# A four-layer graph network on one core: the node pass between two edge passes is taken out

## The chip, the cores and the metric

One NeuronCore of a Trainium2 chip runs the whole program. Its engines are TensorE (PE in the rows; PEld is its weight load), VectorE (DVE), ScalarE (ACT), GpSimd (POOL) and SyncE (SP), which here only issues DMAs. Each engine runs its own list of instructions in order and waits at an instruction until the semaphores that it names have reached their counts. The metric is the device time of one execution in microseconds; lower is better.

## The reference

Four graph layers follow one another on 10,000 nodes of 512 features and 5,000 edges. Each ends in a layer norm of x plus the layer's output. The change touches the first one, a graph convolution that is applied twice (`h @ W1` to 256 features, sums over edges, bias, ReLU, the sums again, then `W2`):

```
def _gcn_conv(x, W, b, src, dst, w, n_nodes):
    h = x @ W
    deg = jax.ops.segment_sum(w, dst, num_segments=n_nodes)
    dinv = jnp.where(deg > 0, jax.lax.rsqrt(deg), 0.0)
    norm = dinv[src] * w * dinv[dst]
    out = jax.ops.segment_sum(h[src] * norm[:, None], dst, num_segments=n_nodes)
    return out + b
...
x = _gcn_conv(node_features, W1, b1, src, dst, w, N)
x = jax.nn.relu(x)
x = _gcn_conv(x, W2, b2, src, dst, w, N)
nrm = jnp.linalg.norm(x, axis=-1, keepdims=True)
return x / jnp.maximum(nrm, EPS)
...
x = _layernorm(x + _L0_gnn_ref(x, edge_index, edge_weight, L0_gnn_W1, L0_gnn_b1, L0_gnn_W2, L0_gnn_b2), axis=-1)
```

The list of edges contains a self loop of weight 1 for every node. The kernel never handles these as edges: a node's own row is added to its sum.

## The kernel before, in words

A first block, `prepare`, sorts the edges by receiver, computes the degrees, mixes the weights of the second layer and writes h = dinv · (x @ W1), 256 columns a node, to the DRAM table `X.h`. Then `layers_block` runs ten passes in the order of `PASSES` (L749). A pass whose name begins with E works on the sorted edges, 128 in a tile, 40 tiles (E3 and E4: 42). One that begins with N works on the nodes, 128 in a tile, 79 tiles. The passes around the change:

- **E1**: GpSimd gathers the sender rows of one tile from `X.h` by an indirect DMA; ScalarE multiplies each row by its edge weight; TensorE turns the tile; VectorE runs a scan along the sorted edges, so that the last edge of each receiver holds the receiver's sum; TensorE turns it back; ScalarE copies it out and SP stores it to the table `r1`, a row an edge.
- **N2**: for each tile of nodes SP loads the nodes' own rows of `X.h` and GpSimd gathers, from `r1`, the row of each node's last edge. VectorE adds the two, scales by dinv and adds b1, applies ReLU and scales again (L1726, L1733, L1739). SP stores the result to the table `g`.
- **E2**: as E1, from `g` to `r2`.
- **N3**: SP loads the rows of `g`, GpSimd gathers from `r2`, VectorE adds them. TensorE turns the tile and multiplies by W2; VectorE scales and adds b2 (`gcn_out`), ScalarE sums the squares, GpSimd takes the inverse root, VectorE scales and adds the residual x (`normalise`), then come the layer norm, the store of x1, the turning of x1 and its product with the next layer's root weights, which is stored to `a1`.

Before E2 and N3 the engines wait until the table that they read is stored.

Within a pass each engine runs a list of stages, each with a lag. In round j a stage of lag l works on tile j − l:

```
    for j in range(head):
        for l, stage in stages:
            if j >= l:
                stage(Step(j - l))
```

`pipelined` writes out the first rounds and runs the others in a loop of four rounds. `unrolled` writes out all. SP's round of N3 is `(0, load), (0, load_residual), (7, store), (10, store_root)`, in this order. Tiles of loaded rows (`xin`), gathered rows (`agg`), residual rows (`res`) and outgoing rows (`outs`) have four buffers each, all parts of the one tensor `rows`. So SP's `load` of tile j waits for `summed` of tile j − 4, `load_residual` of tile j for `y_ready` of tile j − 4 (which `normalise` raises), `store` of tile j − 7 for `finished` (ScalarE's `norm_out`), and `store_root` of tile j − 10 for `root_copied` (ScalarE's `root_copy`). VectorE's `normalise` has lag 3 and ScalarE's `norm_out` and `root_copy` lags 6 and 9 in the kernel before.

The weights reach the chip through two staging buffers (`staged`). ScalarE splits off their high part and VectorE the low part; for N2 and E2 that stands ahead of those passes' rounds.

E3 and E4, later, add their sums to a table with an indirect DMA that accumulates (`scatter`, L1225): GpSimd issues it, and each waits until the one two before it has landed.

Of the kernel before, what the change touches and what calls it, by code (L numbers as in the profile page):

```python
# [7 lines left out]
N, EDGES, DM, DH = 10000, 5000, 512, 256  # L8
HEADS, DK = 8, 64
# [26 lines left out]
def prepare(nc, persist, src, dst, edge_type, edge_weight, mixed_w, att, basis, x, W1, h_rows):  # L36
# [14 lines left out]
    with ctx:  # L51
# [81 lines left out]
        row_tiles = low_bc[:, 0:3072].bitcast(F32)  # L133
# [26 lines left out]
        W1_loaded = sem("W1_loaded")  # L160
# [243 lines left out]
        def _(act):  # L404
# [240 lines left out]
        def _(sp):  # L645
# [5 lines left out]

            view = [basis[layer].rearrange("b (s i) o -> (b s) (i o)", s=QUARTERS) for layer in range(2)]
# [25 lines left out]
            for c in range(NODE_STEPS):  # L678
                load_x(c + 4)
                for k in range(mixes_by(c - 1), mixes_by(c)):  # L680
                    load_bases(k + 2)

# [37 lines left out]
def pipelined(eng, n, *stages):  # L720
# [4 lines left out]
    head = lag + 4 + (n - lag) % 4  # L725
# [23 lines left out]
PASSES = {"E1": D_TILES, "N2": NODE_STEPS, "E2": D_TILES, "N3": NODE_STEPS,  # L749
# [5 lines left out]
GATHERS = ("N2", "N3", "N7")  # L755
GATHERED = ("E1", "E2", "E3", "E4", "E5", "E7")
LOADED = tuple(p for p in PASSES if p not in GATHERED)
SCATTERED = ("E3", "E4", "E5")
# [55 lines left out]
def layers_block(nc, P, x, out, par, drams):  # L814
# [4 lines left out]
    with ctx:  # L819
# [65 lines left out]
        summed = Tally(sem("summed"), ("N2", "N3"))  # L885
        product = Tally(sem("product"), TRANSPOSED, credit=2)
        evacuated = Tally(sem("evacuated"), TRANSPOSED, credit=2)
        added = Tally(sem("added"), ("N2",))
# [10 lines left out]
        finished = Tally(sem("finished"), ("N2", "N3", "N5", "E5", "N7"), credit=4)  # L899
# [61 lines left out]
        def relation(l, r):  # L961
# [4 lines left out]
                   ("N2", 0, relation(0, 0), 4, DM, None), ("N2", 2, square(par.root1), 4, DM, None),  # L966
                   ("E2", 1, relation(0, 1), 4, DM, None),
# [9 lines left out]

        def staging(n):
            k, width = WEIGHTS[n][3:5]
            return staged[:, n % 2, 0:k * width].rearrange("p (k n) -> p k n", k=k)  # L980
# [5 lines left out]
        WEIGHTS_USED = {"E1": 0, "E2": 0, "N3": 3, "E3": 4, "E4": 6, "N5": 7, "E5": 10,  # L986
# [4 lines left out]

        def load_weights(sp, p):

# [8 lines left out]
        def split_weights_high(act, p):  # L1002
            for n, (_, place, _, k, width, after) in weights_before(p):
# [8 lines left out]
        def split_weights_low(dve, p):  # L1012
            for n, (_, place, _, k, width, after) in weights_before(p):
# [7 lines left out]
        XIN_USED = {"E1": scaled, "N2": summed, "E2": scaled, "N3": summed, "E3": scaled,  # L1021
# [4 lines left out]
        AGG_USED = {"N2": summed, "N3": summed, "N5": plain_done, "E5": out_set, "N7": silued}  # L1026
# [4 lines left out]
        STORES = {"E1": X.r1, "N2": X.g, "E2": X.r2, "N3": X.x1, "E3": X.a1, "E4": X.x1,  # L1031
                  "N5": X.x2, "E5": X.x3, "E7": X.r6, "N7": out}
        LOADS = {"N2": X.h, "N3": X.g, "N5": X.a1, "N7": X.x3}

        STORE_LAG = {p: {"N5": 8, "N7": 9}.get(p, 7) for p in PASSES}
        WIDTH = {p: DH if p in ("E1", "N2", "E2") else DM for p in PASSES}
        IN_WIDTH = {p: DH if p in ("E1", "N2", "E2", "N3") else DM for p in PASSES}
# [8 lines left out]
        def _(sp):  # L1046
            for p, n in PASSES.items():
                edge = p[0] == "E"
                if p in ("E1", "E3"):
                    reader = "E3" if p == "E1" else "E4"  # L1050
# [10 lines left out]
                if p in LOADS:  # L1061
# [3 lines left out]
                    if p != "N2":  # L1065

                        maker = {"N3": "N2", "N5": "E3", "N7": "E5"}[p]
                        wait_all(sp, (scattered if p in ("N5", "N7") else stored).through(maker))
# [50 lines left out]
                elif p in RESIDUAL:  # L1119
# [5 lines left out]
                    if p == "N3":  # L1125
                        pipelined(sp, n, (0, load), (0, load_residual), (7, store), (10, store_root))
# [4 lines left out]
                elif p == "N2":  # L1131
# [4 lines left out]
                    pipelined(sp, n, (0, load), (STORE_LAG[p], store))  # L1136
# [11 lines left out]
        def _(pool):  # L1148
# [9 lines left out]
            nc.gpsimd.memset(agg[:, :, 0:DH], 0.0).then_inc(agg_cleared, 1)  # L1158
# [9 lines left out]
            for p, n in PASSES.items():  # L1168
                src_pass = {"N2": "E1", "E2": "N2", "N3": "E2", "E3": "N3", "E4": "E3",
# [17 lines left out]
                if p == "N2":  # L1187
# [4 lines left out]
                def gathers(step, p=p, source=source, edge=edge):  # L1192
# [10 lines left out]
                    width = DH if p in ("N2", "N3") else DM  # L1203
# [4 lines left out]
                def scatter(step, p=p):  # L1208
# [9 lines left out]
                    table = STORES[p]  # L1218
                    if p == "E5":
# [42 lines left out]
                if p in GATHERED:  # L1262
                    if p == "E5":
# [5 lines left out]
                elif p == "N2":  # L1269
                    unrolled(n, (0, gathers))  # L1270
# [9 lines left out]
        def _(pe):  # L1280
# [23 lines left out]
            for p, n in PASSES.items():  # L1304
# [63 lines left out]
                def root_dense(step):  # L1368
                    s2 = step.c % 2
                    pe.wait_ge(x1_split, step.number(1))  # L1370
                    pe.wait_ge(root_set, step.number(1))
                    multiply(pM[:, 2 + s2, :], rT_hi[:, s2, :], rT_lo[:, s2, :], *weights_at(2, DM), 4, DM, False).then_inc(root_done, 1)
# [63 lines left out]
                if p in ("E1", "E2"):  # L1436
                    pipelined(pe, n, (0, turn), (1, turn_back))
# [15 lines left out]
        def _(act):  # L1453
# [3 lines left out]
            for p, n in PASSES.items():  # L1457
# [45 lines left out]
                def scale_edge(step, p=p):  # L1503

                    s = step.c % 4
                    wait(act, xin_in(p).done(p, step))
                    if step.c >= 4:
                        wait(act, transposed.free(p, step, 4))
                    width = IN_WIDTH[p]
# [5 lines left out]
                    else:  # L1515
# [4 lines left out]
                        .then_inc(scaled.sem, 1)  # L1520

# [135 lines left out]
        def _(dve):  # L1657
            for p, n in PASSES.items():
                split_weights_low(dve, p)
                if p == "N2":  # L1660
# [50 lines left out]

                def sum_rows(step, p=p):

                    s = step.c % 4
# [317 lines left out]
```

## Time and profile before

| | |
|---|---|
| median of 3 runs | 2741.88 us (2739.15 to 2746.36) |
| profiled execution, its own time | 2735.48 us |
| its span, first to last instruction | 2733.7 us |
| granted TensorE clock, mean | 0.901 |
| busy: PE, DVE, ACT, POOL | 83%, 67%, 49%, 45% |
| HBM traffic over the span | 196 GB/s |

The span is what the trace covers; the device time has a little around it. In the rows a clock of 1.00 is 2.4 GHz and 0.50 is 1.2 GHz. The passes are recognised in the trace by the line of code and the tables that the instructions name: `rows_h` is `X.h`, `rows_r` is `r1` or `r2`, `rows_g` is `g`, `rows` any of the four buffered tiles.

### The profile page before, as it was taken

Reading aid. Unit: us, or ns where it says so; the run is one execution under the profiler, and the core shown is the slowest. Engines: PE = TensorE matmul, PEld = TensorE weight load, DVE = VectorE, ACT = ScalarE, POOL = GpSimd, SP = SyncE. Lnnn points to the kernel's source line nnn. Section 1 sums busy time; section 2 is a strip of 40 time slices with the busy share of each in tenths; the row PEclk is TensorE's granted clock in tenths of the full one; section 3 lists DMA queues with packets and bytes.
Section 4 is the critical chain, followed back from the end, with each engine's and each line's share of the span. In section 5 each row is a group of like instructions: output and inputs, shape, how many; then the busy total and the mean of one; then the engine's idle time right before and its main releaser. Section 6 shows DMA issues by size and latency. Waiting matters only on the chain. (4 is left out here: it accounts for less than half of the span.)

```text
span 2733.7 us, 47184 instructions
## 1 busy us (share of the span) xinstructions
PE 2281.6 (83%) x11336; PEld 1773.1 (65%) x11336; DVE 1824.0 (67%) x4355; ACT 1339.1 (49%) x2521; POOL 1226.3 (45%) x1418
## 2 busy tenths in 40 slices
PE   5678977600799999898896999599999996999997
PEld 2355645300478888686785777478888885777886
DVE  7348120567577777686785777568788786667887
ACT  0123223500567777664554777544444453336776
POOL 3001111666655555386783778712322222325665
PEclk9799889555599999999898999799999998999999
DMA  7999698776666666588786899712222221547887
GB/s 215 229 243 269 174 281 230 218 213 209 183 185 200 204 198 198 176 156 146 139 155 191 297 301 302 259 39 82 87 78 82 87 77 52 160 143 249 276 268 227
DMA packets 274289, 511.22 MB, mean 187 GB/s; under 512 B 39653, under 2 KB 103081, under 8 KB 265880
## 3 DMA queue, kind: packets, MB, share of 16 engines
q1 hardware_dynamic: 215832, 377.24, 45.1%
q0 software_dynamic: 53712, 127.31, 19.5%
q10 hardware_dynamic: 4656, 5.64, 0.8%
q8 instruction: 36, 0.59, 0.1%
q14 instruction: 53, 0.43, 0.1%
HBM read 353.79 MB, written 183.18 MB: 196 GB/s over the span
## 5 line engine op out<-in xcount | busy, mean ns | idle before, releaser
L1297 PE MATMUL pM<-w_hi,xT_hi 128*128 128x512 f32 (+1 forms) x1606 | 669.9, 417 | 17.3 <-DVE xT_lo L1675 8.8
L1300 PE MATMUL pM<-w_hi,xT_lo 128*128 128x512 f32 (+1 forms) x1606 | 635.4, 396 | 0.0
L1299 PE MATMUL pM<-w_lo,xT_hi 128*128 128x512 f32 (+1 forms) x1606 | 633.1, 394 | 0.0
L1297 PEld LDWEIGHTS pM<-w_hi,xT_hi 128*128 128x128 f32 x1606 | 306.1, 191 | 86.6 <-issue 19.2
L1300 PEld LDWEIGHTS pM<-w_hi,xT_lo 128*128 128x128 f32 x1606 | 305.0, 190 | 68.4
L1299 PEld LDWEIGHTS pM<-w_lo,xT_hi 128*128 128x128 f32 x1606 | 307.1, 191 | 52.6
L1242 POOL TENSOR_TENSOR rstd<-ve,half 128x1 f32<-128x1 f32 x277 | 200.0, 722 | 293.2 <-DVE ve L1772 292.7
L1162 POOL DMA_INDIRECT rows<-rows_r,last_D x237 | 259.7, 1096 | 115.1 <-issue 43.8
L1285 PE MATMUL pT<-ident,y 128*128 128x128 f32 x496 | 107.7, 336 | 210.3 <-ACT y L1518 209.3
L1285 PEld LDWEIGHTS pT<-ident,y 128*128 128x128 f32 x496 | 66.6, 165 | 251.3 <-issue 200.1
L1285 PE MATMUL pT<-ident,rows 128*128 128x128 f32 x1112 | 163.7, 277 | 66.7 <-DMA rows<-rows_x,receivers 26.3
L1469 ACT ACTIVATE xT_hi<-pT 128x512 fp32r<-128x512 f32 (+1 forms) x237 | 123.6, 522 | 193.6 <-PE pT L1285 193.6
L472 POOL DMA_DIRECT2D rows_h<-low_bc x79 | 42.9, 543 | 356.3 <-ACT low_bc L442 356.3
L1285 PEld LDWEIGHTS pT<-ident,rows 128*128 128x128 f32 x1112 | 137.9, 144 | 93.3 <-issue 68.2
L1560 ACT ACTIVATE rows<-y,nb,rstd 128x512 f32<-128x512 f32 x237 | 190.3, 803 | 2.1 <-DVE nb L1778 2.1
L1297 PE MATMUL pM<-w_hi,rT_hi 128*128 128x512 f32 x476 | 190.3, 400 | 0.0
L1300 PE MATMUL pM<-w_hi,rT_lo 128*128 128x512 f32 x476 | 186.2, 391 | 0.0
L1299 PE MATMUL pM<-w_lo,rT_hi 128*128 128x512 f32 x476 | 185.6, 390 | 0.0
L1705 DVE TENSOR_TENSOR_SCAN scan<-same_run_D,scan,pT 128x128 f32<-128x128 f32 (+1 forms) x312 | 128.6, 464 | 82.2 <-PE pT L1285 81.1
L1469 ACT ACTIVATE xT_hi<-scan 128x512 fp32r<-128x512 f32 x124 | 78.3, 632 | 198.6 <-PE pM L1300 167.7
L529 PE MATMUL ps_h<-W_sb,xT 128*128 128x256 f32 x632 | 161.0, 401 | 2.8 <-ACT low_bc L442 2.8
L1761 DVE BATCH_NORM_STATS2 stats<-y 128x6 f32<-128x512 f32 x237 | 163.1, 688 | 0.2
(326 smaller groups left out, 4899.7 us busy)
## 6 DMA issues: line engine op xcount, KB each, us to landing
bases<-in_L_gnn_basis_dram SPq DMA_DIRECT2D x64, 960.0 KB, 10.3
rows_x<-rows SPq DMA_DIRECT2D x237, 256.0 KB, 3.2
rows<-rows_x SPq DMA_DIRECT2D x237, 256.0 KB, 4.3
low_bc<-in_x_dram SPq DMA_DIRECT2D x79, 256.0 KB, 10.3
rows<-in_x_dram SPq DMA_DIRECT2D x79, 256.0 KB, 2.8
rows_a<-rows SPq DMA_DIRECT2D x79, 256.0 KB, 2.7
rows<-rows_a SPq DMA_DIRECT2D x79, 256.0 KB, 4.1
out_dram<-rows SPq DMA_DIRECT2D x79, 256.0 KB, 4.1
```

Of the source, the lines that this page charges most:

```text
L472: pool.dma_start(rows_of(h_rows, c), h_tiles[:, c % 4, :]).then_inc(h_stored[c % 4], 16)
L529: last = nc.tensor.matmul(ps_h[:, 0:DH], xT[:, c % 2, k * 128:(k + 1) * 128], W1_sb[:, k, :], start=k == 0, stop=k == DM // 128 - 1)
L1162: pool.indirect_dma_start(out=tile[:, ring.slot(p, step), 0:width], out_offset=None, in_=source, in_offset=bass.IndirectOffsetOnAxis(ap=ta ...
L1242: nc.gpsimd.tensor_tensor(rstd[:, s:s + 1], ve[:, s:s + 1], half[:, 0:1], ALU.pow).then_inc(rstd_ready.sem, 1)
L1285: last = nc.tensor.transpose(pT[:, s, k * 128:(k + 1) * 128], tile[:, k * 128:(k + 1) * 128], P.ident[:, :])
L1297: nc.tensor.matmul(dst[:, 0:width], hi[:, at], high_w(k), start=begin and k == 0, stop=False, skip_group_check=not begin)
L1299: nc.tensor.matmul(dst[:, 0:width], hi[:, at], low_w(k), start=False, stop=False, skip_group_check=not begin)
L1300: last = nc.tensor.matmul(dst[:, 0:width], lo[:, at], high_w(k), start=False, stop=k == k_tiles - 1, skip_group_check=not begin)
L1469: nc.scalar.activation(xT_hi[:, s2, 0:width], source, ACT.Relu if p == "N5" else ACT.Copy).then_inc(high.sem, 1)
L1560: nc.scalar.activation(outs[:, stored.slot(p, step), :], y[:, s, :], ACT.Identity, scale=rstd[:, s:s + 1], bias=nb[:, s:s + 1]).then_inc(f ...
L1705: last = nc.vector.tensor_tensor_scan(scan[:, s2, k * 128:(k + 1) * 128], side.same_run[:, bass.ds(step.number(0, 128), 128)], pT[:, s2, k ...
L1761: nc.vector.bn_stats(stats[:, s, :], tile).then_inc(bn_done.sem, 1)
```

## The change

The pass N2 and the tables `g` and `r1` go. `X.h` becomes 272 columns wide: 256 of h and 16 times the node's dinv (a second activation in `scale_h`), and has 256 spare rows. E1's sums stay on the chip: ScalarE copies each tile into a place of its own (`hold_row`), 30 in the buffers `agg`, `agg2`, `res` and `outs` and 10 in `staged`. When the last gather has landed, GpSimd adds them to the rows of `X.h`, 40 accumulating scatters with 16 zero columns for the dinv, each waiting for the one two before it. Bias, ReLU and the second scaling are applied wherever a row is read: in E2 per gathered edge row (`bias_rows` on VectorE, `relu_rows` on ScalarE), in N3 per loaded node row. VectorE's and ScalarE's stages of N3 behind the sum get one more lag; SP's, TensorE's and GpSimd's keep theirs. The three weights that N2 and E2 had split are loaded in E2 and split in pieces within the first rounds of N3, where SP also issues the loads of the next three weights. The clearing of `agg` moves from the start of E1 to the start of N3.

```diff
@@ scale_h (prepare)
-                nc.scalar.activation(h_tiles[:, c % 4, :], ps_h[:, 0:DH], ACT.Copy, scale=P.dinv[:, c:c + 1]).then_inc(h_scaled, 1)
+                nc.scalar.activation(h_tiles[:, c % 4, DH:DX], P.dinv[:, c:c + 1].broadcast_to([128, DX - DH]), ACT.Copy)
+                nc.scalar.activation(h_tiles[:, c % 4, 0:DH], ps_h[:, 0:DH], ACT.Copy, scale=P.dinv[:, c:c + 1]).then_inc(h_scaled, 1)
@@
-PASSES = {"E1": D_TILES, "N2": NODE_STEPS, "E2": D_TILES, "N3": NODE_STEPS,
+PASSES = {"E1": D_TILES, "E2": D_TILES, "N3": NODE_STEPS,
@@ load_weights
+            if p == "E2":
+                wait_all(sp, scattered.through("E1"))
+                sp.wait_ge(w_low, 1)
+                for n in (1, 2):
+                    sp.dma_start(staging(n), WEIGHTS[n][2]).then_inc(w_loaded[n % 2], 16)
+                return
@@ SP, N3
-                        pipelined(sp, n, (0, load), (0, load_residual), (7, store), (10, store_root))
+                        pipelined(sp, n, (0, load), (0, load_residual), (7, store), (10, store_root),
+                                  (0, lambda step: load_next(sp, step)), least=32)
@@ scatter (GpSimd)
+                    if p == "E1":
+                        pool.indirect_dma_start(
+                            out=table, out_offset=bass.IndirectOffsetOnAxis(ap=P.scatter_D[:, step.c:step.c + 1], axis=0),
+                            in_=held_row(step), in_offset=None,
+                            bounds_check=table.shape[0] - 1, oob_is_err=True, compute_op=ALU.add).then_inc(scattered.sem(p, step), 16)
+                        return
@@ GpSimd, E1
+                    if p == "E1":
+                        unrolled(n, (0, gathers))
+                        wait_all(pool, gathered.through("E1"))
+                        pool.wait_ge(r1_cleared, 2)
+                        unrolled(n, (0, scatter))
@@ ScalarE
+                def hold_row(step, p=p):
+                    wait(act, product.done(p, step))
+                    act.wait_ge(r1_cleared, 2)
+                    nc.scalar.activation(held_row(step)[:, 0:DH], pM[:, step.c % 2, 0:DH], ACT.Copy).then_inc(evacuated.sem, 1)
...
-                if p in ("E1", "E2"):
-                    pipelined(act, n, (0, scale_edge), (2, copy_out))
+                if p == "E1":
+                    unrolled(n, (0, scale_edge), (2, hold_row))
+                elif p == "E2":
+                    wait_all(act, scattered.through("E1"))
+                    pipelined(act, n, (0, relu_rows), (0, scale_edge), (4, copy_out))
...
-                    pipelined(act, n, (6, norm_out), (0, take_high), (7, take_x1_high), (2, sum_squares), (9, root_copy), (7, set_root))
+                    pipelined(act, n, (7, norm_out), (0, relu_rows), (1, take_high), (8, take_x1_high), (3, sum_squares), (10, root_copy),
+                              (8, set_root), (0, lambda step: split_piece_high(act, step)), least=20)
@@ VectorE
+                def bias_rows(step, p=p):
+                    wait(dve, xin_in(p).done(p, step))
+                    tile = xin[:, xin_in(p).slot(p, step), :]
+                    scale = tile[:, DH:DH + 1] if p == "E2" else col(P.dinv, step)
+                    nc.vector.scalar_tensor_tensor(tile[:, 0:DH], tile[:, 0:DH], scale, b1[:, :], ALU.mult, ALU.add)\
+                        .then_inc(biased.sem, 1)
...
-                elif p == "N2":
-                    pipelined(dve, n, (0, sum_rows), (1, scale_rows), (2, relu_scaled))
+                elif p == "E2":
+                    pipelined(dve, n, (0, bias_rows), (2, run_sums))
...
-                    pipelined(dve, n, (4, statistics), (0, sum_rows), (4, variance), (1, take_low), (4, add_epsilon),
-                              (2, gcn_out), (3, normalise), (5, shift), (7, take_x1_low))
+                    pipelined(dve, n, (5, statistics), (0, bias_rows), (1, sum_rows), (5, variance), (2, take_low), (5, add_epsilon),
+                              (3, gcn_out), (4, normalise), (6, shift), (8, take_x1_low),
+                              (0, lambda step: split_piece_low(dve, step)), least=24)
```

GpSimd from E1 to the next pass, in the kernel before. `gather_D` is the list of senders, `last_D` the list of each node's last edge; the names in brackets are the semaphores that an instruction waits for.

```order
L1162 DMA rows<-rows_h,gather_D 128x256 x4
L1162 DMA rows<-rows_h,gather_D 128x256 [waits scaled] x36
L1162 DMA rows<-rows_r,last_D 128x256 [waits stored3,stored2,agg_cleared,stored1,stored0]
L1162 DMA rows<-rows_r,last_D 128x256 x3
L1162 DMA rows<-rows_r,last_D 128x256 [waits summed] x75
L1162 DMA rows<-rows_g,gather_D 128x256 [waits stored3,stored2,summed,stored1,stored0]
```

And in the changed kernel:

```order
L1226 DMA rows<-rows_h,gather_D 128x272 x4
L1226 DMA rows<-rows_h,gather_D 128x272 [waits scaled] x36
L1285 DMA rows_h<-rows,scatter_D 10256x272 [waits gathered3,r1_cleared,gathered2,evacuated,gathered1,gathered0]
L1285 DMA rows_h<-rows,scatter_D 10256x272 [waits evacuated]
L1285 DMA rows_h<-rows,scatter_D 10256x272 [waits scattered0,evacuated]
L1285 DMA rows_h<-rows,scatter_D 10256x272 [waits scattered1,evacuated]
```

Between the gathers of E1 and those of E2, 79 gathers have gone and 40 scatters have come, each from the third on behind the landing of the one two before it.

One round of VectorE in N3 before; `loaded` is the load by SP, `y<-y,rn,rows` is `normalise`:

```order
L1761 BN_STATS stats<-y 128x6 [waits y_ready]
L1726 SCALAR_TENSOR_TENSOR scan<-rows,has_edge 128x256 [waits transposed,agg_in3,loaded3]
L1767 BN_AGGR mv<-stats 128x2 [waits bn_done]
L1678 TENSOR_TENSOR xT_lo<-pT,xT_hi 128x256 [waits high]
L1772 TENSOR_SCALAR ve<-mv 128x1 [waits mean_ready]
L1746 SCALAR_TENSOR_TENSOR y<-pM,dinv,b 128x512 [waits finished,product]
L1754 SCALAR_TENSOR_TENSOR y<-y,rn,rows 128x512 [waits res_in1,inv_norm]
L1778 SCALAR_TENSOR_TENSOR nb<-mv,rstd 128x1 [waits rstd_ready]
L1685 TENSOR_TENSOR rT_lo<-pM,rT_hi 128x512 [waits x1_high]
```

And in the changed kernel; `rows<-rows,dinv,b` is `bias_rows`:

```order
L1853 BN_STATS stats<-y 128x6 [waits y_ready]
L1821 SCALAR_TENSOR_TENSOR rows<-rows,dinv,b 128x256 [waits loaded2]
L1831 SCALAR_TENSOR_TENSOR scan<-rows,has_edge 128x256 [waits transposed,agg_in1,relued]
L1859 BN_AGGR mv<-stats 128x2 [waits bn_done]
L1782 TENSOR_TENSOR xT_lo<-pT,xT_hi 128x256 [waits high]
L1864 TENSOR_SCALAR ve<-mv 128x1 [waits mean_ready]
L1838 SCALAR_TENSOR_TENSOR y<-pM,dinv,b 128x512 [waits finished,product]
L1846 SCALAR_TENSOR_TENSOR y<-y,rn,rows 128x512 [waits res_in2,inv_norm]
L1870 SCALAR_TENSOR_TENSOR nb<-mv,rstd 128x1 [waits rstd_ready]
L1789 TENSOR_TENSOR rT_lo<-pM,rT_hi 128x512 [waits x1_high]
```

The wait for the load has moved from the sum to the new first computation of the round, and everything behind it is one tile older than before: `normalise` works on tile j − 4 where it worked on j − 3.

One round of SP in the changed N3, and the first row of the next round:

```order
L1138 DMA rows<-rows_h 128x272 [waits summed]
L1149 DMA rows<-in_x_dram 128x512 [waits y_ready]
L1158 DMA rows_x<-rows 128x512 [waits finished]
L1153 DMA rows_a<-rows 128x512 [waits root_copied]
L1138 DMA rows<-rows_h 128x272 [waits summed]
```

The order of SP's round is the same as before, with the table `rows_h` in the place of `rows_g`; its waits are for tiles j − 4, j − 4, j − 7 and j − 10, as before.

## Rows read from the trace of the kernel before

**Rows 1.** E1, N2, E2, N3: length; PE, PEld, DVE, ACT, POOL busy; PEclk; DMA share; GB/s.

```profile
481.10:549.50 68.40, 46.82 (x160) 25.31 (x160) 36.09 (x82) 37.57 (x83) 41.11 (x41) 0.50 0.73 221
549.50:680.00 130.50, 0.00 (x0) 0.00 (x0) 94.35 (x240) 2.75 (x2) 89.55 (x80) 0.50 0.71 211
680.00:745.00 65.00, 49.59 (x164) 26.33 (x164) 33.94 (x80) 33.55 (x80) 40.35 (x41) 0.50 0.63 185
745.00:1128.00 383.00, 372.84 (x1860) 309.05 (x1860) 285.40 (x709) 267.70 (x547) 193.46 (x316) 0.99 0.62 195
```

**Rows 2.** Timeline at the borders of N2, E2, N3 (start, duration, engine, idle before).

```profile
679.42 1.00 POOL L1162 DMA_INDIRECT rows<-rows_g,gather_D  x1 [7.08 <-DMA rows_g<-rows]
...
744.08 1.00 POOL L1162 DMA_INDIRECT rows<-rows_r,last_D  x1 [9.42 <-DMA rows_r<-rows]
```

**Rows 3.** Source lines L1162 and L1726: E1's gathers, N3's sums (min/median/max ns, first and last start).

```profile
L1162 POOL DMA_INDIRECT rows<-rows_h,gather_D x40: 996/1002/1119, 482.3 to 538.8; - x40
...
L1726 DVE SCALAR_TENSOR_TENSOR scan<-rows,has_edge x79: 466/469/514, 749.0 to 1102.7; 128x256 f32<-128x256 f32 x79
```

**Rows 4.** Source line L1225 in E3: the accumulating scatters.

```profile
L1225 POOL DMA_INDIRECT rows_a<-rows,scatter_S x42: 1552/1592/3118, 1157.2 to 1291.6; - x42
...
DMA to landing us min/median/max: 4.5/5.1/8.8
```

**Rows 5.** Timeline of GpSimd at E3's end, where only scatters are left.

```profile
1270.26 1.59 POOL L1225 DMA_INDIRECT rows_a<-rows,scatter_S  x1 [0.30 <-issue]
...
1291.57 1.55 POOL L1225 DMA_INDIRECT rows_a<-rows,scatter_S  x1 [0.30 <-issue]
```

**Rows 6.** DMA issues: count, KB each, median us from issue to landing.

```profile
staged<-rows_mixed SPq DMA_DIRECT2D x4, 1024.0 KB, 6.8
...
rows<-rows_x,gather_S POOLq DMA_INDIRECT x42, 4.3
...
rows<-rows_h,gather_D POOLq DMA_INDIRECT x40, 3.7
```

**Rows 7.** Source line L1518: ScalarE's scaling of a 256-wide tile.

```profile
L1518 ACT ACTIVATE y<-rows,weights x80: 492/508/510, 488.9 to 737.9; 128x256 f32<-128x256 f32 x80
```

**Rows 8.** Timeline of N3's steady rounds, in the loop.

```profile
902.60 0.35 SPq L1090 DMA_DIRECT2D rows_a<-rows  x1
...
903.14 0.35 SPq L1075 DMA_DIRECT2D rows<-rows_g  x1
...
904.56 0.38 PE L1285 MATMUL pT<-ident,scan 128*128 128x128 f32 x2
...
904.68 0.74 DVE L1754 SCALAR_TENSOR_TENSOR y<-y,rn,rows 128x512 f32<-128x512 f32 x1
...
904.98 0.38 ACT L1469 ACTIVATE xT_hi<-pT 128x256 fp32r<-128x256 f32 x1 [1.18 <-PE pT L1285]
...
905.59 0.35 SPq L1086 DMA_DIRECT2D rows<-in_x_dram  x1
...
906.19 0.36 SPq L1095 DMA_DIRECT2D rows_x<-rows  x1
...
906.60 0.59 ACT L1493 ACTIVATE rows<-pM 128x512 f32<-128x512 f32 x1
```

**Rows 9.** Timeline of N3's first rounds, before the loop.

```profile
758.08 0.47 DVE L1726 SCALAR_TENSOR_TENSOR scan<-rows,has_edge 128x256 f32<-128x256 f32 x1
...
759.58 0.74 DVE L1754 SCALAR_TENSOR_TENSOR y<-y,rn,rows 128x512 f32<-128x512 f32 x1
...
760.35 0.33 SPq L1086 DMA_DIRECT2D rows<-in_x_dram  x1
...
760.73 0.43 SPq L1075 DMA_DIRECT2D rows<-rows_g  x1
```

**Rows 10.** Source line L1075 between 770 and 1100 us: landing of N3's loads.

```profile
DMA to landing us min/median/max: 2.1/2.4/3.8
```

**Rows 11.** Windows: 60 us of `prepare`, the columns of rows 1.

```profile
360.00:420.00 60.00, 39.28 (x193) 25.87 (x190) 11.37 (x4) 15.55 (x29) 7.98 (x15) 0.80 1.00 280
```

More of the change, by code:

```diff
@@ L717, in back, with pipelined @@
         return Step(self.c - k, self.i)
-def pipelined(eng, n, *stages):
+def pipelined(eng, n, *stages, least=0):
     lag = max(l for l, _ in stages)
-    head = lag + 4 + (n - lag) % 4
+    head = max(lag + 4, least)
+    head += (n - head) % 4
     for j in range(head):
@@ L1157, in _ @@
             pool.wait_ge(half_set, 1)
-            nc.gpsimd.memset(agg[:, :, 0:DH], 0.0).then_inc(agg_cleared, 1)
+            for room, _, count in HELD:
+                nc.gpsimd.memset(room[:, 0:count * DX].rearrange("p (s n) -> p s n", n=DX)[:, :, DH:DX], 0.0).then_inc(r1_cleared, 1)
             def gather(p, step, ring, tile, width, table, source):
@@ L1186, in _ @@
                     pool.wait_ge(spare_filled, 4 * 16)
-                if p == "N2":
+                if p == "N3":
+                    nc.gpsimd.memset(agg[:, :, 0:DH], 0.0).then_inc(agg_cleared, 1)
                     pool.wait_ge(agg_cleared, 1)
@@ L1436, in _ @@
                 if p in ("E1", "E2"):
-                    pipelined(pe, n, (0, turn), (1, turn_back))
+                    pipelined(pe, n, (0, turn), (1 if p == "E1" else 2, turn_back))
                 elif p == "E5":
@@ L1505, in scale_edge @@
                     s = step.c % 4
+                    width = WIDTH[p]
+                    if p == "E2":
+                        wait(act, relued.done(p, step))
+                        settle(act)
+                        nc.scalar.activation(y[:, s, 0:width], y[:, s, 0:width], ACT.Copy, scale=col(P.weights, step)).then_inc(scaled.sem, 1)
+                        return
                     wait(act, xin_in(p).done(p, step))
@@ L1715, in sum_rows @@
-                    wait(dve, xin_in(p).done(p, step))
+                    wait(dve, relued.done(p, step))
                     wait(dve, agg_in.done(p, step))
-                    width = DH
-                    if p == "N3":
-                        if step.c >= 2:
-                            wait(dve, transposed.free(p, step, 2))
-                        into = scan[:, step.c % 2, 0:width]
-                    else:
-                        wait(dve, finished.free(p, step, 4))
-                        into = y[:, s, 0:width]
@@ L1725, in sum_rows @@
-                    gathered_rows, own = agg[:, agg_in.slot(p, step), 0:width], xin[:, xin_in(p).slot(p, step), 0:width]
-                    nc.vector.scalar_tensor_tensor(into, gathered_rows, col(P.has_edge, step), own, ALU.mult, ALU.add)\
-                        .then_inc(summed.sem, 1)
-                def scale_rows(step, p=p):
-                    s = step.c % 4
-                    wait(dve, summed.done(p, step))
-                    nc.vector.scalar_tensor_tensor(y[:, s, 0:DH], y[:, s, 0:DH], col(P.dinv, step), b1[:, :],
-                                                   ALU.mult, ALU.add).then_inc(added.sem, 1)
@@ L1736, in relu_scaled @@
-                def relu_scaled(step, p=p):
-                    wait(dve, added.done(p, step))
-                    wait(dve, stored.free(p, step))
-                    nc.vector.tensor_scalar(outs[:, stored.slot(p, step), 0:DH], y[:, step.c % 4, 0:DH], 0.0,
-                                            col(P.dinv, step), ALU.max, ALU.mult).then_inc(finished.sem, 1)
+                    if step.c >= 2:
+                        wait(dve, transposed.free(p, step, 2))
+                    gathered_rows, own = agg[:, agg_in.slot(p, step), 0:DH], xin[:, xin_in(p).slot(p, step), 0:DH]
```

123 lines of the change are left out of this document (89 added, 34 removed).

## The prediction

> **What bounds the kernel now.** I read the windows of the four passes first, since one share over the whole span mixes stages with different limits [rows 1]. N2 takes 130.5 us in which TensorE does nothing and VectorE is busy for 94.35. E1 and E2 take 68.4 and 65 us; no engine is busy for more than 50 of them, and they go at the pace at which rows are gathered. N3 is another thing: TensorE is busy for 372.84 of 383 us at a clock of 0.99. Its sums begin 79 times between 749.0 and 1102.7 us [rows 3], which is 353.7 / 78 = 4.53 us a tile, and 4.66 once the fill is over ((1102.7 − 758.1) / 74, from tile 4 on) [rows 3, 9]. TensorE bounds N3, everything else there fits into 4.66 us. So two questions decide: what the scatters cost that replace N2, and whether the longer chain of N3 still fits.
>
> **N2 goes, the scatters come.** Before, from E1's last gather at 538.8 us [rows 3] to E2's first at 679.42 [rows 2] there are 140.6 us. After, the last gather must land, 3.7 us [rows 6], to 542.5, and then GpSimd issues 40 scatters. One takes it 1.59 us [rows 4] and 0.30 to the next instruction [rows 5], so 1.9 us is the lower bound of the pace. The upper bound is the end of E3, where nothing else is left on GpSimd and seven such scatters, of 512 columns, take 1291.57 − 1270.26 = 21.3 us, 3.04 each [rows 5]: each waits for the landing of the one two before it, which is 5.1 us [rows 4]. Here a row has 272 columns, about half the bytes, moved by the same latencies; I take 2.6, a little nearer to the upper row than to the lower. The last is issued at 542.5 + 39 × 2.6 = 643.9 and has landed some 4.5 later; E2 begins at 648.7 and not at 679.42: −31 us (lower bound −58, upper −13).
>
> The Trainium skill (DMA: Bandwidth & Descriptors, section Anatomy of one DMA — SWDGE (gpsimd) path) gives a DMA about 2.0 us and its bytes at 436 GB/s. By that the 256 KB scatter of E3 would land in 2.6 us and one of 136 KB in 2.3, the wait would cost nothing, and the scatters would go at 1.9 us, which is 27 us better. The row says 5.1 us for the accumulating 256 KB, so trace and rule differ, and I go by the row.
>
> **E2.** Its 40 gathers and its tail now take 744.08 − 679.42 = 64.7 us [rows 2]. Per tile it gains a bias on VectorE (0.47 us, the same form as the sum in rows 9) and a ReLU on ScalarE (0.51, the form of rows 7) before the scaling. A buffer is free for the fourth gather after it when the scaling is done: 3.7 landing + 0.47 + 0.51 + 0.51 + about 0.3 for GpSimd's next instruction is 5.5 us for four tiles, 1.4 a tile, against 1.41 now in E1 ((538.8 − 482.3) / 40) [rows 3]. So it nearly fits; with the scans and copies that stand between on the same two engines I take 1.55. That is +6 us, and with the longer tail and the clearing of `agg`, which now stands before N3's gathers, +8 (0 to 16).
>
> **N3, the term that decides.** The sum stands one round later than the load, and `normalise`, `norm_out` and `root_copy` are one tile older, but SP's round is what it was. Followed tile by tile: in round j SP's load of the residual waits for `normalise` of tile j − 4. That had lag 3 and was done by VectorE in round j − 1; now it has lag 4 and is done in round j. SP issues in order, so the load of tile j + 1, which opens VectorE's round j + 1, is queued behind it. Before, the loop from a load back to the next ran over two rounds; now it closes within one, and a DMA landing is in it every time. Its length in the loop of four rounds:
> - bias 0.47 (the form of the sum in rows 9);
> - from the start of the sum to the end of `normalise` 759.58 + 0.74 − 758.08 = 2.24 [rows 9];
> - to SP's residual load 905.59 − 905.42 = 0.17 [rows 8];
> - to its store 0.60, from there to the store of the root product 0.54 and to the next load 0.54 (906.19 − 905.59 and 903.14 − 902.60; the middle one stands in no row without a wait, I give it the last one's) [rows 8];
> - landing 2.4 [rows 10].
>
> The sum is 6.96, say 7.0 us against 4.66. The other way round the loop is ScalarE's: bias 0.47, sum 0.47, TensorE's turn to `take_high` 904.98 − 904.56 = 0.42, from there to the end of `root_copy` 907.19 − 904.98 = 2.21 [rows 8]: 3.57, with 0.17 more to SP's store of the root product 3.74, where the first way arrives at 4.02; it decides nothing in the loop. In the rounds that are written out, SP needs 0.38 from one DMA to the next and 0.03 after `normalise` [rows 9], and there ScalarE's way is the longer one: 3.57 + 0.03 + 0.38 + 2.4 = 6.4. The first rounds have no store and no root product yet: 0.47 + 2.24 + 0.03 + 0.38 + 2.4 = 5.5, and 5.9 with the store.
>
> Rounds from tile 4, before which nothing changes, to tile 78: 3 × 5.5 + 3 × 5.9 + 25 × 6.4 (to round 35, where SP's loop begins) + 43 × 7.0 = 495 us. Three loads of 1 MB for the next weights stand in SP's queue in this pass, each landing 6.8 us after its issue [rows 6] ahead of a load that the loop waits for; I count 3 us each, 9. The last sum follows its bias by a round's rest of 4. That is 508 against 1102.7 − 758.1 = 344.6: +163 us. What the pieces of weight splitting add to VectorE and ScalarE lies in the time in which both now wait for the load; VectorE has 285.4 / 79 = 3.6 and ScalarE 3.4 us of work a round [rows 1] plus about 0.5 each, and the round is 6 to 7. The landing may be between 2.1 and, in a few cases, 3.8 [rows 10], so a round is worth 6.1 to 7.5 and the term 163 ± 35. TensorE no longer bounds N3: it is busy for 372.84 / 79 = 4.7 of each 7 us.
>
> **`prepare`.** ScalarE gets 79 activations of 16 columns. They cost at least nothing: this stretch is full of DMA (share 1.00) and ScalarE is busy for 15.55 of 60 us [rows 11]. At most it is 79 × 0.51 = 40, the price of a 256-wide one [rows 7]. I take 3, near the lower end, as DMA covers it.
>
> **Sum.** −31 + 8 + 163 + 3 = +143 us on the profiled execution, whose own time of 2735.48 is 6.4 below the median of 2741.88: about 2879 there, 2885 as a median.
>
> **Rivals.**
> - *N3 stays with TensorE; the change is faster.* Were the loads as early as before, N3 would keep 4.66 us a tile, since VectorE with 4.1 and ScalarE with 3.9 us of work fit into it [rows 1]. Time: 2741.9 − 31 + 8 + 3 + 4 for one more round of drain = 2726. For it speaks that TensorE now waits for nothing and that four buffers stand ready. Against it: a buffer that SP may not fill is no lead. It decides from the point where the loop is under 4.66 us; without the landing it is 4.6, so the rows would have to land at once. Chance 0.05.
> - *TensorE's clock falls.* Each round leaves TensorE without work for some 2 us. If it then ran at 1.2 GHz throughout, a round of N3 would be 2 × 4.66 = 9.3 us, 68 rounds × (9.3 − 6.8) = +170 on top: 3056. For it speaks E1, granted 0.50 while TensorE shows 46.82 of 68.4 us busy in short turns [rows 1]; against it 0.80 in a part of `prepare` with 39.28 of 60 [rows 11], and that at the lower clock TensorE would be busy without a break, which is how it came to 0.99 in N3. Chance 0.05. The Trainium skill (TensorE: Matmul & The Clock Gate, section HAM oscillation — how this bites in real kernels) describes such loops, whose matmuls are broken by a wait for a DMA each round and which drop back to half the clock; E1's row agrees, the row of `prepare` only in part.
> - *The scatters go at E3's pace and E2 at its upper bound*: 2741.9 − 13 + 16 + 163 + 10 = 2918. It lies within the range and I count it to the forecast, as the direction and the cause are the same.
>
> **How the numbers follow.** The forecast, N3 bound by its loads, has 0.87, with the third rival in it; the two others 0.05 each; 0.03 is left for a loop that costs only a few tens of us. From the bounds above (scatters −27 to +18, E2 ± 8, N3 ± 35, `prepare` −3 to +37, not all at one end) the range is 2820 to 2965. A measurement of this kernel tells about 0.3% from no change. Faster by more than that: only the first rival, 0.05. Within it: 0.02. Slower: 0.93.
>
> **What would show it.** Right: N2 is gone and E2 starts near 649; N3 is 540 to 560 us long instead of 383; VectorE's idle time in it stands before `bias_rows` and ends with the landing of the load from `rows_h`; TensorE waits for the sum in every round; a load's issue follows the store of the root product at once; the scatters are 2.3 to 2.9 us apart. Wrong: sums of N3 less than 5.5 us apart, or loads that have landed long before `bias_rows`; scatters 1.9 or over 3.1 us apart; a clock of N3 near 0.5.

## The result and the profile after

The changed kernel takes 2949.79 us (median, 2946.2 to 2950.93) against 2744.12 of the kernel before, measured beside it: a ratio of 1.0746, 95% interval 1.072 to 1.0772. It is slower, as forecast, by 206 us where the prediction had 143. Its profiled execution has a span of 2948.7 us, 215.0 longer than the 2733.7 of before.

The windows of the four stretches of after (columns as in [rows 1]): E1, the scatters that replace N2, E2, N3 with its drain.

```profile
490.06:551.03 60.97, 44.63 (x156) 24.35 (x157) 34.31 (x79) 33.99 (x79) 40.04 (x40) 0.50 0.47 141
551.03:648.23 97.20, 1.40 (x6) 0.60 (x4) 0.85 (x2) 0.77 (x2) 62.03 (x41) 0.50 0.54 58
648.23:721.93 73.70, 48.40 (x164) 28.79 (x164) 50.59 (x121) 49.89 (x120) 40.99 (x42) 0.50 0.65 189
721.93:1342.00 620.07, 447.73 (x1863) 348.46 (x1863) 320.58 (x800) 313.44 (x638) 195.81 (x316) 0.87 0.41 127
```

N2's 130.5 us have gone and 97 us of scatters stand in their place. But N3, 383 us with TensorE busy for 372.84 of them in [rows 1], now takes 620, with TensorE busy for 447.73 and its DMA share down from 0.62 to 0.41. Nothing is saturated there. What the time goes to stands in the page of after, in its costliest groups (busy, mean ns | idle before, and what ended it):

```profile
L1821 DVE SCALAR_TENSOR_TENSOR rows<-rows,dinv,b 128x256 f32<-128x256 f32 x79 | 38.3, 484 | 281.7 <-DMA rows<-rows_h 281.7
...
L1359 PE MATMUL pT<-ident,scan 128*128 128x128 f32 x158 | 38.4, 329 | 172.2 <-DVE scan L1831 171.8
```

VectorE waits 281.7 us ahead of `bias_rows` (L1821) for the load of the h rows, and TensorE 171.8 for the sum (L1831) behind it. One round in the timeline of after (start, duration, engine) shows why the load is late; it answers to [rows 8]:

```profile
1005.18 0.48 DVE L1821 SCALAR_TENSOR_TENSOR rows<-rows,dinv,b 128x256 f32<-128x256 f32 x1 [3.83 <-DMA rows<-rows_h]
1005.59 0.48 DVE L1831 SCALAR_TENSOR_TENSOR scan<-rows,has_edge 128x256 f32<-128x256 f32 x1
...
1007.15 0.74 DVE L1846 SCALAR_TENSOR_TENSOR y<-y,rn,rows 128x512 f32<-128x512 f32 x1
...
1008.07 0.35 SPq L1149 DMA_DIRECT2D rows<-in_x_dram  x1
1008.73 0.35 SPq L1158 DMA_DIRECT2D rows_x<-rows  x1
1009.45 0.36 SPq L1153 DMA_DIRECT2D rows_a<-rows  x1
1010.00 0.35 SPq L1138 DMA_DIRECT2D rows<-rows_h  x1
...
1013.05 0.48 DVE L1821 SCALAR_TENSOR_TENSOR rows<-rows,dinv,b 128x256 f32<-128x256 f32 x1 [3.89 <-DMA rows<-rows_h]
```

Read it as a ring, a chain of waits that ends where it began. Bias, sum, `normalise` (L1846) until 1007.89; 0.18 later SP issues the residual load that waited for it, then x1's store, the root store, and only then the next load, 1010.00. It lands 3.05 us later and the next bias starts. From bias to bias the ring is 7.87 us long, and no engine is busy through it.

Against the trace of before, the 215.0 us are:

| part | measured | predicted |
|---|---|---|
| `prepare`: E1's first gather 490.06, was 482.3 | +7.8 | +3 |
| N2 out, scatters in: E2's first gather 648.23, was 679.42 | −39.0 net of `prepare` | −31 |
| E2: first gather to N3's first, 73.7, was 64.7 | +9.0 | +8 |
| N3: first gather 721.93 to last sum 1316.3 = 594.4, was 358.6 | +235.8 | +163 |
| all behind it | +1.4 | 0 |

So one term carries the miss: N3, 73 us too small, while the scatters cost 8 us less than predicted.

### The profile page after: what moved, and what is told of

Same layout as the page of the kernel before. It is cut to its first block and busy times, and to the rows that moved or that the text cites. A ratio compares the mean times of both kernels' runs of the same rounds, so it can differ in the third digit from the quotient of the medians.

```text
span 2948.7 us, 45736 instructions
## 1 busy us (share of the span) xinstructions
PE 2354.4 (80%) x11336; PEld 1815.2 (62%) x11336; DVE 1779.7 (60%) x4246; ACT 1402.2 (48%) x2728; POOL 1196.0 (41%) x1381
## 5 line engine op out<-in xcount | busy, mean ns | idle before, releaser
L1371 PE MATMUL pM<-w_hi,xT_hi 128*128 128x512 f32 (+1 forms) x1606 | 683.1, 425 | 18.3 <-DVE xT_lo L1779 9.9
L1374 PE MATMUL pM<-w_hi,xT_lo 128*128 128x512 f32 (+1 forms) x1606 | 650.1, 405 | 0.0
L1373 PE MATMUL pM<-w_lo,xT_hi 128*128 128x512 f32 (+1 forms) x1606 | 648.0, 403 | 0.0
L1374 PEld LDWEIGHTS pM<-w_hi,xT_lo 128*128 128x128 f32 x1606 | 313.6, 195 | 71.0
L1821 DVE SCALAR_TENSOR_TENSOR rows<-rows,dinv,b 128x256 f32<-128x256 f32 x79 | 38.3, 484 | 281.7 <-DMA rows<-rows_h 281.7
L1371 PE MATMUL pM<-w_hi,rT_hi 128*128 128x512 f32 x476 | 199.9, 420 | 0.0
L1226 POOL DMA_INDIRECT rows<-rows_r,last_D x158 | 169.2, 1071 | 63.5 <-issue 29.6
L1373 PE MATMUL pM<-w_lo,rT_hi 128*128 128x512 f32 x476 | 193.4, 406 | 0.0
L1305 POOL TENSOR_SCALAR sq<-sq 128x1 f32<-128x1 f32 x79 | 21.2, 268 | 392.4 <-ACT prod L1637 392.4
L1359 PE MATMUL pT<-ident,scan 128*128 128x128 f32 x158 | 38.4, 329 | 172.2 <-DVE scan L1831 171.8
```

Source lines behind the costliest of these rows:

```text
L1226: pool.indirect_dma_start(out=tile[:, ring.slot(p, step), 0:width], out_offset=None, in_=source, in_offset=bass.IndirectOffsetOnAxis(ap=ta ...
L1305: nc.gpsimd.tensor_scalar(sq[:, s:s + 1], sq[:, s:s + 1], 1e-24, None, ALU.max).then_inc(bounded.sem, 1)
L1359: last = nc.tensor.transpose(pT[:, s, k * 128:(k + 1) * 128], tile[:, k * 128:(k + 1) * 128], P.ident[:, :])
L1371: nc.tensor.matmul(dst[:, 0:width], hi[:, at], high_w(k), start=begin and k == 0, stop=False, skip_group_check=not begin)
L1373: nc.tensor.matmul(dst[:, 0:width], hi[:, at], low_w(k), start=False, stop=False, skip_group_check=not begin)
L1374: last = nc.tensor.matmul(dst[:, 0:width], lo[:, at], high_w(k), start=False, stop=k == k_tiles - 1, skip_group_check=not begin)
```

## The experiments

### Which wait closes the ring

**all_later** gives SyncE's round in N3 the extra tile of lag that the change gave to the other engines.

```
-pipelined(sp, n, (0, load), (0, load_residual), (7, store), (10, store_root),
+pipelined(sp, n, (0, load), (1, load_residual), (8, store), (11, store_root),
```

> The changed kernel with SyncE's round in N3 moved by one as the compute stages were: load 0, residual load 1, store 8, root store 11, instead of 0, 0, 7, 10. Theory (the four transfers stand in one in-order queue, so that three waits on work of the same round hold the next load back, and the loop closes within one round): the loads come early again, N3's sums go back to 4.7 us apart, and N3 from its first gather to its last sum to about 367 us (358.6 before, and two rounds more of fill and of waits for weights) instead of 594. The time is then 2950 - 227 = about 2722, faster than the kernel before. Rival (the round is long of itself: the wider rows, the bias and ReLU on VectorE and ScalarE, the lower TensorE clock): sums stay 7 or more apart, 2900 or more.

Measured: 2721.15 us, ratio to before 0.9923 (0.9898 to 0.9948). N3 runs from its first gather at 714.2 to its last sum at 1085.1, 370.9 us. Its window and a piece of its timeline:

```profile
906.00:1070.00 164.00, 164.00 (x829) 137.22 (x828) 137.72 (x344) 131.42 (x275) 83.20 (x137) 1.00 0.64 200
```

```profile
1000.04 0.35 SPq L1138 DMA_DIRECT2D rows<-rows_h  x1
...
1004.10 0.47 DVE L1821 SCALAR_TENSOR_TENSOR rows<-rows,dinv,b 128x256 f32<-128x256 f32 x1
...
1005.01 0.35 SPq L1138 DMA_DIRECT2D rows<-rows_h  x1
...
1008.86 0.47 DVE L1821 SCALAR_TENSOR_TENSOR rows<-rows,dinv,b 128x256 f32<-128x256 f32 x1
```

The row of VectorE has no idle time ahead of the bias any more: the load issued at 1000.04 is used at 1004.10 or later. TensorE is busy for 164.00 of 164.00 us at a clock of 1.00, and the rounds are 4.76 long. The wider rows, the bias, the ReLU and the pieces of weight splitting are all still there, so they did not make N3 long. The theory holds, and the rival falls: the lags of these three transfers alone are worth 229 us. The store of x1 moved along with the other two; its share was not tried by itself, but in the round of after shown above it waits for nothing: the `norm_out` that it needs had ended by 1002.36, ahead of the bias at 1005.18.

**residual_later** and **root_later** move one transfer each: lags 0, 1, 7, 10 and 0, 0, 7, 11.

> Only the residual load of N3 waits one round later (0, 1, 7, 10). Theory A (two waits close the loop, the residual's on normalise and the root store's on root_copy, and each alone is enough): ScalarE's way is left, from the bias to the end of root_copy 3.63 us in the trace of after, 0.17 to the root store, 0.55 to the load and 2.6 to 3.05 landing: 6.9 to 7.4 a round instead of 7.85, some 2905 us (2890 to 2925). Theory B (the residual's wait on normalise alone holds the load): sums 4.7 apart, about 2725.

> Only the root store of N3 waits one round later (0, 0, 7, 11). Theory A (each of the two waits is enough): the residual's way is the longer one in the loop of four rounds and stays as it is, 7.8 a round; in the rounds that are written out at most 0.2 a round is gained: 2940 to 2950 us. Theory B' (it is the root store's wait that holds the load): about 2725.

Measured: 2857.86 us (ratio 1.0421, 1.0395 to 1.0446) and 2938.93 us (1.0716, 1.069 to 1.0742). The second is what theory A said, a little below it. The first says that neither theory had its number: a ring is left, but a shorter one than A's 6.9 to 7.4, with 6.83 and 6.60 in the two rounds of its timeline:

```profile
1002.68 0.48 DVE L1821 SCALAR_TENSOR_TENSOR rows<-rows,dinv,b 128x256 f32<-128x256 f32 x1 [2.55 <-DMA rows<-rows_h]
...
1005.63 0.59 ACT L1569 ACTIVATE rows<-pM 128x512 f32<-128x512 f32 x1
...
1006.25 0.36 SPq L1153 DMA_DIRECT2D rows_a<-rows  x1
...
1007.28 0.35 SPq L1138 DMA_DIRECT2D rows<-rows_h  x1
...
1009.51 0.48 DVE L1821 SCALAR_TENSOR_TENSOR rows<-rows,dinv,b 128x256 f32<-128x256 f32 x1 [2.90 <-DMA rows<-rows_h]
...
1013.31 0.36 SPq L1153 DMA_DIRECT2D rows_a<-rows  x1
...
1013.86 0.35 SPq L1138 DMA_DIRECT2D rows<-rows_h  x1
...
1016.11 0.48 DVE L1821 SCALAR_TENSOR_TENSOR rows<-rows,dinv,b 128x256 f32<-128x256 f32 x1 [2.62 <-DMA rows<-rows_h]
```

The root store follows the end of `root_copy` (L1569) at 1006.22 by 0.03, so ScalarE's way is the ring now, as theory A said: two waits close it, and both have to move. What is new is the landing. With only the root store close ahead of it the load lands in 2.23 and 2.25 us after its issue, not in 3.05. That is a hint at the missed term.

**before_load_late** makes the ring in the kernel before, without anything else of the change.

```
-pipelined(sp, n, (0, load), (0, load_residual), (7, store), (10, store_root))
+pipelined(sp, n, (1, load), (0, load_residual), (7, store), (10, store_root))
```

> The kernel before, N2 and all, with one number changed: N3's load is issued one round later (lag 1 instead of 0) against the other three transfers, which is the relation that the changed kernel has. Rows are 256 wide, nothing is added to N3's arithmetic. Theory (the order in SyncE's queue alone makes the loop): a round is the 7.85 of after less the bias of 0.41, 7.4 us, so N3 grows by about 75 x 2.75 = 206 us and the time is 2950 (2900 to 2970). Rival (it is the additions to N3's arithmetic, or the rows of 272 columns): no more than 30 us over the kernel before, under 2775.

Measured: 2940.8 us, ratio 1.0728 (1.0699 to 1.0757). N3 runs from 744.13 to a last sum at 1304.0, 559.9 us, 201 more than before. Its timeline:

```profile
1006.38 0.48 DVE L1726 SCALAR_TENSOR_TENSOR scan<-rows,has_edge 128x256 f32<-128x256 f32 x1 [3.41 <-DMA rows<-rows_g]
...
1010.70 0.35 SPq L1075 DMA_DIRECT2D rows<-rows_g  x1
...
1013.79 0.48 DVE L1726 SCALAR_TENSOR_TENSOR scan<-rows,has_edge 128x256 f32<-128x256 f32 x1 [3.86 <-DMA rows<-rows_g]
```

7.41 us a round, the 7.85 of after less its bias, with 256-wide rows and a landing of 3.09. One lag changed in the kernel before costs 198 us, without anything else of the change.

### Why the load lands in 3.05 and not in 2.4

The prediction took the landing from [rows 10]. There too the same three transfers of 256 KB go ahead of each load, but SP had to wait for the root store between them. Ahead of the root store and the load at 902.60 and 903.14 of [rows 8], the timeline of before has

```profile
900.72 0.35 SPq L1086 DMA_DIRECT2D rows<-in_x_dram  x1
901.33 0.36 SPq L1095 DMA_DIRECT2D rows_x<-rows  x1
```

so they stand 2.42, 1.81 and 0.54 us ahead of the load, and such loads land in 2.4, the median of [rows 10]. In after they stand 1.93, 1.27 and 0.55 ahead, and it lands in 3.05: half a microsecond closer, 0.65 later. It looks like a backlog of bytes. N3's first rounds in after, where the three join one by one, point the same way (timeline; the bias that each load releases stands behind it):

```profile
742.02 0.33 SPq L1149 DMA_DIRECT2D rows<-in_x_dram  x1
742.39 0.43 SPq L1138 DMA_DIRECT2D rows<-rows_h  x1
...
744.99 0.48 DVE L1821 SCALAR_TENSOR_TENSOR rows<-rows,dinv,b 128x256 f32<-128x256 f32 x1 [1.80 <-DMA rows<-rows_h]
...
753.34 0.33 SPq L1149 DMA_DIRECT2D rows<-in_x_dram  x1
753.71 0.44 SPq L1158 DMA_DIRECT2D rows_x<-rows  x1
754.19 0.43 SPq L1138 DMA_DIRECT2D rows<-rows_h  x1
...
757.40 0.48 DVE L1821 SCALAR_TENSOR_TENSOR rows<-rows,dinv,b 128x256 f32<-128x256 f32 x1 [2.82 <-DMA rows<-rows_h]
...
781.71 0.34 SPq L1149 DMA_DIRECT2D rows<-in_x_dram  x1
...
781.98 0.59 ACT L1569 ACTIVATE rows<-pM 128x512 f32<-128x512 f32 x1
782.10 0.43 SPq L1158 DMA_DIRECT2D rows_x<-rows  x1
782.60 0.41 SPq L1153 DMA_DIRECT2D rows_a<-rows  x1
783.05 0.46 SPq L1138 DMA_DIRECT2D rows<-rows_h  x1
...
786.41 0.49 DVE L1821 SCALAR_TENSOR_TENSOR rows<-rows,dinv,b 128x256 f32<-128x256 f32 x1 [3.45 <-DMA rows<-rows_h]
```

One transfer ahead: 2.60 us. Two: 3.21. Three: 3.36. These rounds are written out, and SP's issues stand 0.37 to 0.50 apart; in the loop, at 0.55 to 0.72, three make 3.05. Where the loop turns back to its start the load follows the root store by 1.10, and it lands in 2.68 (1002.50 to 1005.18 in after). Two runs, one execution each, test this against the other candidate, the row of 1088 bytes.

**small_others**:

```
-sp.dma_start(res[:, s, :], node_rows(source, step))
+w = 32 if p == "N3" and (step.i is not None or step.c >= 4) else DM
+sp.dma_start(res[:, s, 0:w], node_rows(source[:, 0:w], step))
 (and 0:32 in N3's two stores)
```

Here and in the next cut the semaphore increments at the ends of the lines are left out, here also the copies of x that fill both tables.

> The changed kernel, its waits and its order as they are, but the three transfers of N3 that stand ahead of the load in SyncE's queue carry 32 columns instead of 512 (residual load from tile 4 on, store of x1, store of the root product; the rest of these rows is left out, both tables are filled with copies of x ahead of E2 so that later passes read numbers, which makes the time of the whole kernel meaningless). Only N3's rounds are to be read. Theory (the load lands late because it is queued behind the bytes of the other three): its landing falls from 3.05 to about 2.2, as in the run in which only the root store stood right ahead of it, and a round from 7.85 to 7.0. Rival (the load lands in 3.05 whatever is ahead of it, by its 272 columns or its 1088-byte rows): rounds stay at 7.8.

**narrow_load**:

```
+sp.dma_start(xin[:, s, 0:DH], node_rows(LOADS[p][:, 0:DH], step))   # in N3, was 0:IN_WIDTH[p]
```

> The changed kernel with N3's load taking only the 256 columns that it uses of the 272 (rows of 1024 bytes out of a pitch of 1088; nothing that N3 reads is left out). Theory (the landing is the queue's, not the row's): landing within 0.15 of 3.05 and rounds within 0.2 of 7.85, time 2930 to 2955. Rival (the odd row length costs): landing 2.4, rounds 7.2, 2895 to 2905.

Measured, small_others, its timeline in the loop:

```profile
1219.56 0.48 DVE L1828 SCALAR_TENSOR_TENSOR rows<-rows,dinv,b 128x256 f32<-128x256 f32 x1 [2.94 <-DMA rows<-rows_h]
...
1222.42 0.35 SPq L1151 DMA_DIRECT2D rows<-in_x_dram  x1
1223.03 0.36 SPq L1161 DMA_DIRECT2D rows_x<-rows  x1
1223.64 0.36 SPq L1155 DMA_DIRECT2D rows_a<-rows  x1
1224.19 0.35 SPq L1139 DMA_DIRECT2D rows<-rows_h  x1
...
1226.50 0.48 DVE L1828 SCALAR_TENSOR_TENSOR rows<-rows,dinv,b 128x256 f32<-128x256 f32 x1 [2.98 <-DMA rows<-rows_h]
```

Same order and same waits; the landing is 2.31 and the round 6.94. Measured, narrow_load: 2938.79 us, the loads' median landing 3.1 as in after, rounds of 7.7 to 7.8 (1025.49, 1033.16, 1040.94). The bytes ahead of the load make the late landing; the odd row length does not, to within 0.1 to 0.2 us a round.

### The scatters

**plain_scatter** drops `compute_op=ALU.add` from E1's scatter, so that the sums replace the rows of h instead of being added to them; it ran once.

> The changed kernel with E1's 40 scatters writing instead of adding (the addition to the rows of h is left out, the sums replace them). Theory (the accumulation makes the landing of 3.9 us, and the wait for the scatter two before makes the pace): landing falls under 3.4, and the pace from 2.36 to 1.85 (1.55 of GpSimd's own and 0.30 between), 18 to 20 us less between the first scatter and E2's first gather. Rival (an indirect DMA of 128 rows lands in 3.7 to 3.9 either way, as the gathers do): pace stays at 2.3 to 2.4.

**later_and_four** is all_later with

```
-if step.c >= 2:
-    wait(pool, scattered.done(p, step.back(2)))
+back = 4 if p == "E1" else 2
+if step.c >= back:
+    wait(pool, scattered.done(p, step.back(back)))
```

and 512 spare rows in h and x3 instead of 256, used four tiles in turn.

> SyncE's round moved by one as in the run before (0, 1, 8, 11), and E1's scatters wait for the one four before instead of two; the sums that have no row go to four sets of spare rows in turn instead of two, so that no two scatters in flight meet. Theory (the wait for the landing sets the pace): pace 1.85 instead of 2.36, 39 x 0.5 = 20 us less, 2721 - 20 = about 2701, 1.5% under the kernel before. Rival (the accumulating transfers share one limit, four in flight land later by as much): pace stays over 2.2, 2715 to 2721.

Measured, by the source line of the scatter in after, plain_scatter and later_and_four (min/median/max ns, first and last start; landing):

```profile
L1285 POOL DMA_INDIRECT rows_h<-rows,scatter_D x30: 1548/1548/1632, 551.0 to 618.9; - x30
L1285 POOL DMA_INDIRECT rows_h<-staged,scatter_D x10: 1548/1548/1549, 621.5 to 643.1; - x10
...
DMA to landing us min/median/max: 3.7/3.9/4.0
```

```profile
L1285 POOL DMA_INDIRECT rows_h<-rows,scatter_D x30: 982/982/1043, 545.8 to 593.7; - x30
L1285 POOL DMA_INDIRECT rows_h<-staged,scatter_D x10: 982/982/983, 595.4 to 610.3; - x10
...
DMA to landing us min/median/max: 2.4/2.5/2.5
```

```profile
L1288 POOL DMA_INDIRECT rows_h<-rows,scatter_D x30: 1550/1550/1631, 548.9 to 602.8; - x30
L1288 POOL DMA_INDIRECT rows_h<-staged,scatter_D x10: 1550/1550/1551, 604.6 to 621.3; - x10
...
DMA to landing us min/median/max: 3.7/3.8/4.0
```

After: 92.1 / 39 = 2.36 us apart. Without the addition 64.5 / 39 = 1.65, below the 1.85 expected, since the issue itself is shorter too, 0.98 instead of 1.55; it is still above GpSimd's own 0.98 + 0.30, so the wait for the landing goes on holding it in part. With the wait for the one four before 72.4 / 39 = 1.86, GpSimd's own 1.55 and 0.30, and the landing stays at 3.8: the wait alone set the pace. Four may be in flight now, but at this pace only 3.8 / 1.86 = 2.0 are, on the mean, against 3.9 / 2.36 = 1.7 in after; whether more of them at once would slow each other is not shown.

The median of later_and_four is 2708.98 us, ratio 0.9873 (0.9847 to 0.9899), and not the 2701 expected. To see whether the 20 us reach the end, both kernels ran again on one chip.

> The kernel with SyncE's round moved by one, again, beside the next one on the same chip. N3's repair alone: ratio to the kernel before 0.990 to 0.995, E1's scatters 2.36 apart.

> The same with E1's scatters waiting for the one four before, beside the last one on the same chip. Theory (the 20 us that the scatters' pace saves in the trace reach the end, since E2 waits for the last of them): 15 to 22 us, 0.6 to 0.8%, under the last one. Rival (the spread of prepare's end, 483.6 to 490.1 us in six profiles, or a later stage takes most of it back): under 10 us.

Measured: 2723.5 us (0.9938, 0.9915 to 0.9961) and 2707.44 us (0.987, 0.9848 to 0.9891): 16 us between the medians, where single executions spread over 2710.73 to 2734.13 and 2700.99 to 2712.53. Most of the 20 us arrives. This version is 1.3% faster than the kernel before and 8% faster than the changed one.

## Why the prediction was right, and which term was not

- *What bounds N3.* Right: the ring through SP's queue, as the prediction followed it, its two ways, and that the longer chain fits in TensorE's 4.66 us if the loads are early (all_later: rounds of 4.76, TensorE busy throughout). before_load_late reproduces the cause without the rest of the change.
- *The length of the ring: the mis-sized term.* The step was "landing 2.4", with 2.1 to 3.8 and so 6.1 to 7.5 a round as bounds. Taken from [rows 10], it was the landing of a load whose three forerunners stood spread over 2.42 us. The prediction's own pitches, 0.60 + 0.54 + 0.54 = 1.68, had put them closer, and it counted their issue and not their bytes. Measured in the loop: 0.41 + 2.30 + 0.18 + 0.66 + 0.72 + 0.55 + 3.05 = 7.87 against 6.96; 0.65 of the 0.9 is the landing, the rest the spacing of SP's issues. The 7.87 lie above the upper of the two bounds.
- *The written-out rounds*, predicted at 6.4 with ScalarE's way the longer, take 7.2 to 7.8. The way was right and the landing short: from the bias at 779.02 to the end of `root_copy` (L1569) at 782.57 are 3.55 (predicted 3.57), then 0.03, 0.45 to the load and 3.36 of landing (taken: 2.4), 7.39 in all. The residual's way is level with it there: x1's store goes at 782.10, and 0.4 to 0.5 behind it SP could have issued the root store, which went at 782.60. So root_later, which takes ScalarE's way out, shortens tiles 10 to 35 only from 202.1 to 198.5 us.
- *The same in us*, by the starts of the biases in after: tiles 4 to 10 take 39.0 (predicted 34.2), tiles 10 to 35 202.1 (169, with the three weight loads at 3 each, which cost 4.3 to 4.7), tiles 35 to 78 338.9 (301): +4.8, +33.1 and +37.9, all of the 76 us by which these rounds exceed the working. The term, +235.8, lies outside its own 163 ± 35. That the time still lies within 2820 to 2965 is luck: the range had room for errors of the scatters, E2 and `prepare`, and they took little of it: E2 and `prepare` 6 us more than forecast, the scatters 8 less.
- *The scatters.* E2's first gather was forecast for 648.7 and came at 648.23, which is luck, by two errors that cancel: the pace is 2.36, nearer to the lower row than to the upper, and `prepare` ended 7.8 us later. The choice of 2.6 was on the wrong side of the middle; both bounds hold. The wait for the landing is the mechanism (later_and_four). The third rival's pace, E3's 3.04, did not come. The Trainium skill (DMA: Bandwidth & Descriptors, section Anatomy of one DMA — SWDGE (gpsimd) path) makes 136 KB land in 2.3 us by its figures, an estimate; plain_scatter's 2.5 agrees, the adding scatter's 3.9 does not.
- *E2.* +9.0 for +8. Its gathers are 1.57 apart (648.23 to 709.3), for 1.55. The working's 1.41 for E1 divides by 40 where 40 gathers have 39 gaps, so it should be 1.45; no term uses it.
- *`prepare`.* E1's first gather lies at 482.3 and 481.1 us in the two traces with the old `prepare`, and at 483.6 to 490.1 in the seven in which `prepare` is that of after, mean 486.9: some 5 us, near the 3 taken; after itself is the latest of them. (In small_others, later_and_four and four_again, which also copy more rows at the start, it lies at 489.1 to 494.3.) Whether the 16-column activation or the wider rows cost them was not tried.
- *Rivals.* "N3 stays with TensorE" is what the change would have done with SP's lags moved: it gave 2726, all_later measures 2721. The clock did fall, to 0.87 over N3 [rows 1: 0.99], though not near 0.5; in the round shown VectorE waits for nothing but the load, and the round ahead of it, with a granted clock of 0.69 from its bias at 997.42 to 1002.50 against 1.00 from 1005.18 to 1011.00, takes 7.76 us against 7.87. So the clock is not in the ring. From 906 to 1070 us of all_later it is 1.00.
- *Of the marks named ahead:* N3 at 540 to 560 us failed (594 to its last sum). Idle time before `bias_rows` that the load ends, the load directly behind the root store and scatters 2.3 to 2.9 apart were seen.

## What to carry to other kernels

When a stage is added to a software pipeline, the lags of every engine are to be gone through, the DMA-issuing queue's among them; a wait in that queue holds back all that is issued behind it, and a ring that ran over two rounds can close within one without any engine being full. When a transfer changes its place in a queue, its landing is to be taken from a row with the same bytes as close ahead of it, not from its own rows of before. Where two waits close such a ring, moving one of them can give little: here 92 us and 11 us, and 229 with all of SP's lags moved.

## What the runs showed of the hardware that was not expected

- A load of 136 KB lands 2.2 to 2.3 us after its issue behind one 256 KB store 0.55 to 1.03 ahead of it, or behind three transfers of 16 KB. It lands in 2.60 behind one load of 256 KB issued 0.37 ahead. Behind three of 256 KB it is 2.4 (128 KB, the first of them 2.42 ahead), 3.05 (1.93 ahead) and 3.36 (1.34 ahead).
- An accumulating scatter of 128 rows of 1088 bytes costs GpSimd 1.55 us and lands in 3.9; the same without the addition costs 0.98 and lands in 2.5. Issued every 1.86 us instead of every 2.36, the accumulating ones land no later.
